# One of each head's thirty-two score additions moves from GpSimd to TensorE

## The chip, the cores and the metric

The kernel runs on one core of one Trainium2 chip. The metric is the device time of the whole program in microseconds (us); lower is better. Engines are named as the profile names them: PE is TensorE (PEld its weight loads), ACT ScalarE, DVE VectorE, POOL GpSimd, SP the SyncE queue that issues transfers.

## The reference, cut to what matters

The program is a small vision tower: a tokenizer, a state-space layer, a layer that the change concerns, a filter layer and a layer of experts. The layer concerned builds each token's key and value, for each of 8 heads, out of a table with 64 x 64 entries. Each of two factors has 64 scores per token; an entry's score is the sum of one score of the first factor and one of the second; the 16 best sums go through a softmax, and their table rows are added with those weights. Causal attention follows.

```
q = (x @ Wq_pk).reshape(b, n, P, HEADS, DIM_KEY).transpose(2, 0, 1, 3, 4)
sim = jnp.einsum('pbnhd,pkhd->pbnhk', q, pk_keys)
scores, idx = jax.lax.top_k(sim, PK_TOPK)
...
score = (scores[0][..., :, None] + scores[1][..., None, :]).reshape(b, n, HEADS, PK_TOPK * PK_TOPK)
final_scores, pk_idx = jax.lax.top_k(score, FINAL_TOPK)
...
k = jnp.einsum('bnhk,bnhkd->bnhd', kv_scores, keys_table[ind])
v = jnp.einsum('bnhk,bnhkd->bnhd', kv_scores, values_table[ind])
```

## The kernel before, in words

The kernel gathers nothing by index. For each head it finds the token's cut (the 16th best sum), subtracts it from the first scores, forms **all** 4096 sums, and gives each sum the weight exp(sum) where the sum is not negative and 0 elsewhere. A matmul of the table with these weights gives keys and values at once. There are 769 distinct tokens (padded to 770 columns), taken in two halves of 384 and 386 columns (`SPLIT`).

A head's 4096 sums are done in 32 **chunks** of 128 rows (`c` from 0 to 31). Row (i, j) of chunk `c` is first score i plus second score 2c + j. A chunk passes through five stations, each on its own engine with a queue in program order:

- SP, `spread` (lines 335 to 343): a transfer copies two rows of second scores from device memory to all 128 partitions of one of 8 slots of `sp_sb` (`NS`). Slot `c % 8` is free once the addition that read it is done (`dp_ready`).
- POOL, `add` (lines 499 to 504): one 128 x 770 addition of the slot and of `s0r`, the first scores with each row doubled, into one of 4 slots of `d_sb` (`ND`). It waits for the transfer and for the weighing of four chunks earlier (`w_ready`).
- ACT, `exps` (lines 697 to 702): exp of each half into PSUM bank 0 or 1 (`ps[:, 0]`, `ps[:, 1]`). Each bank is used again for the next chunk, so it waits for the weighing of the chunk before.
- DVE, `weigh` (lines 1043 to 1048): (sum >= 0) times exp, each half, into one of 4 slots of `w_sb` (`NW`). It waits for the matmul of four chunks earlier (`w_used`).
- PE, `gather` (lines 1415 to 1427): one matmul for each half, table block by weights, accumulated over the head's 32 chunks in PSUM banks 4 and 5. One matmul of this program in 32 bits shows as two MATMUL records, so a chunk has four.

The order of each queue is written out by hand: the main loops run over heads `h` and chunks `c`, and other work hangs on chosen chunks. On PE: the attention of head h-1 in two halves a = 0, 1, at c = 16a plus 0 (`queries`, every second head), 3 (`key_scores`), 7 (`values`), 11 (`turn_probs`) and 13 (`output`); and at c = 24 and 25 `turn_first`, which transposes the next head's first scores into PSUM banks 2 and 3. On ACT: `prob_exps` at 16a + 8, `values_out` at 16a + 10, `probs_out` at 16a + 13 (it waits for `turn_probs`), and `first_out` at c = 27 and 28, which copies banks 2 and 3 into `s0r` and counts `s0_out`. On DVE: `mask_scores` at 16a + 5 (it waits for `key_scores`), and the search for the best scores of later heads (`prepare`).

At a change of head, DVE does `weigh(h+1, 0)` and then `normed_kv(h)` (lines 1050 to 1062): it waits for the last matmul of head h (`acc0_done`, then `w_used`) and reads banks 4 and 5. PE's `gather(h+1, 0)` waits for that read (`acc_read`), since it overwrites the banks. After the last head comes a tail with the rest of attention, the filter and the experts.

Of the kernel before, what the change touches and what calls it, by code (L numbers as in the profile page):

```python
# [19 lines left out]
ALU = mybir.AluOpType  # L20
# [21 lines left out]
H = 8  # L42
# [77 lines left out]
sp0 sp1 sp2 sp3 sp4 sp5 sp6 sp7 dp_ready e_ready w_ready w_used acc0_done acc_read  # L120
# [13 lines left out]
def tower(nc, xT, tokp, p64, p128, const, sel, pkw, table, wqo, fir, moe, moe_w, out):  # L134
    with ExitStack() as ctx:
# [183 lines left out]
        @block.sync  # L319
        def _(sp):  # L320
            for dst, src, done in (
                (x_sb[:], xT, s.in_x), (p64_sb[:], p64, s.in_p64), (tokp_sb[:], tokp, s.in_tokp), (pkw_sb[:], pkw, s.in_keys),
                (wqo_sb[:], wqo, s.in_wqo), (moe_sb[:], moe, s.in_moe), (fir_sb[:], fir, s.in_fir),
            ):
                sp.dma_start(dst, src).then_inc(done, 16)

            for g in range(NTG):
                sp.dma_start(tab_sb[:, g].rearrange("p c k -> p (c k)"), table[g].rearrange("(j i) c k -> i j (c k)", j=2)).then_inc(tab_in[g], 16)

            def store_second(p):  # L330

                sp.wait_ge(s.unit_out, SECOND_OUT[p])
                sp.dma_start(s1d[p, :, 0:WIDE], s1f[:, p]).then_inc(s.s1_stored, 16)

            def spread(h, c):

                sp.wait_ge(s.dp_ready, nth(h, c))
                if c == 0 and h % 2 == 0:
                    sp.wait_ge(s.s1_stored, 16 * (h // 2 + 1))
                at = h * NK + 2 * c  # L340
                src = s1d.rearrange("a p n -> (a p) n")[at:at + 2]
                sp.dma_start(sp_sb[:, c % NS], src[:, 0:WIDE].unsqueeze(0).broadcast_to([NK, 2, WIDE])
                             ).then_inc(sp_in[c % NS], 16)

            def store_z(h):

                sp.wait_ge(s.z_out, h + 1)
                if h:
                    sp.wait_ge(s.z_in, 16 * h)
                sp.dma_start(zd[:, 0:CLS].rearrange("a (n t) -> (a n) t", n=NTILE), zt[0:NTILE]).then_inc(s.z_stored, 16)  # L350
                sp.dma_start(zd[:, CLS:FLAT], zt[NTILE:NTILE + 1, h:h + 1]).then_inc(s.z_stored, 16)

            def spread_z(h):
                sp.wait_ge(s.z_stored, 32 * (h + 1))
                if h:
                    sp.wait_ge(s.acc_read, 2 * h + 2)
                sp.dma_start(zb[:, 0:FLAT], zd[:, 0:FLAT].broadcast_to([128, FLAT])).then_inc(s.z_in, 16)

            def next_table(h, g):

                sp.wait_ge(s.w_used, NW + (h - 1) * 2 * CH + (g + 1) * GRP)
                sp.dma_start(tab_sb[:, g].rearrange("p c k -> p (c k)"),
                             table[h * NTG + g].rearrange("(j i) c k -> i j (c k)", j=2)).then_inc(tab_in[g], 16)

            def expert_weights(i):
                if i == 0:
                    sp.wait_ge(s.s1_stored, 16 * (H // 2))
                sp.dma_start(moew[:, i], moe_w[:, i]).then_inc(s.in_moe_w, 16)

            sp.wait_ge(s.even_ready, 1)  # L370
            store_second(0)
            for h in range(H):
                for c in range(2 * CH):
                    spread(h, c)
                    g = c // GRP
                    if c % GRP == 0 and c < CH and h > 0:
                        next_table(h, NTG // 2 + g)
                    if c % GRP == 0 and c >= CH and h < H - 1:
                        next_table(h + 1, g - NTG // 2)
                    if c == Z_STORE_AT:  # L380
                        store_z(h)
                    if c == Z_LOAD_AT:
                        spread_z(h)
                    if h == 0 and c == NS:
                        store_second(1)
                    if h == 1 and c in (0, NS):
                        store_second(2 + c // NS)
                    if h == MOEW_AT and c % 6 == 3 and c // 6 < 5:
                        expert_weights(c // 6)

            for a, (lo, hi) in enumerate(HALF_T):
                sp.wait_ge(s.out_ready, a + 1)
                sp.dma_start(out[:, lo:hi], rest[:, lo:hi]).then_inc(s.out_done, 16)
            sp.wait_ge(s.out_done, 32)

        @block.gpsimd
        def _(pool):
# [88 lines left out]
            pool.sem_inc(s.dp_ready, NS)  # L486
# [9 lines left out]
            pl(nc.gpsimd.memset(firw[:, FARS:NEARS, 1], 0.0))  # L496
            nc.gpsimd.tensor_copy(firw[0:D, 0, 0], fir_sb[0:D, PAIRS + 1 + D:PAIRS + 1 + 2 * D]).then_inc(s.fir_w, 1)

            def add(h, c):
                pool.wait_ge(sp_in[c % NS], 16 * (h * (2 * CH // NS) + c // NS + 1))  # L500
# [4 lines left out]

            for h in range(H):
                for c in range(2 * CH):
                    add(h, c)

            pool.wait_ge(s.s1_stored, 16 * (H // 2))  # L510
            nc.gpsimd.memset(xpad[:, :, 0:FAR + 1], 0.0).then_inc(s.pad_ready, 1)
# [8 lines left out]
        def _(act_):  # L520
# [95 lines left out]
            def first_out(h, half):  # L616

                act.wait_ge(s.s0_done, 2 * h + half + 1)
                if half == 0 and h > 1:
                    act.wait_ge(s.dp_ready, NS + (h - 1) * 2 * CH)  # L620
                lo, hi = SPLIT[half]
                nc.scalar.copy(s0r[:, h % 2, lo:hi], ps[:, 2 + half, 0:hi - lo]).then_inc(s.s0_out, 1)  # L622

# [185 lines left out]
        def _(dve_):  # L809
# [414 lines left out]
        def _(pe_):  # L1224
# [190 lines left out]
            def gather(h, c):  # L1415
# [203 lines left out]
            for h in range(H):  # L1619
                for c in range(2 * CH):  # L1620
# [132 lines left out]
```

## Time and profile before

| | |
|---|---|
| median of 3 runs | 559.0 us (557.06, 559.0, 564.17) |
| the profiled execution | 558.46 us, span 556.7 us, mean granted clock 0.959 |
| busy time, share of span | PE 533.9 us (96%), PEld 314.4 (56%), DVE 426.0 (77%), ACT 380.4 (68%), POOL 446.2 (80%) |
| HBM read | 123.43 MB |

The span runs from the first instruction to the last; about 1.8 us of the profiled execution's time lie around it. The loop over heads runs from 60.2 us (the first addition) to 487.6 us (the last table matmul starts). In the span's 40 slices the granted TensorE clock is 9 tenths or more in all slices of the loop. A PE record's length includes the pipeline, so records of neighbours overlap: the distance from start to start is what a matmul takes from the engine.

### The profile page before, as it was taken

What the parts mean: (1) busy time and instruction counts of PE and PEld (TensorE: products, weight loads), DVE (VectorE), ACT (ScalarE), POOL (GpSimd) and SP (SyncE); (2) the same over time, 40 slices, a digit from 0 to 9 for tenths busy, and PEclk for the clock granted to TensorE, in tenths of its full rate; (3) what the DMA queues carried; (4) which work ended last, traced back from release to release, by engine and by line L of the source; (5) the groups of instructions that cost most, each with busy time, mean ns of one, the idle gap of its engine ahead of it and who ended that gap; (6) DMA issues with size and microseconds to landing.
All of it is one profiled execution on the core that took longest, in us unless ns stands there. A gap on an engine that the chain in (4) does not pass through costs nothing.

```text
span 556.7 us, 8494 instructions
## 1 busy us (share of the span) xinstructions
PE 533.9 (96%) x2110; PEld 314.4 (56%) x2110; DVE 426.0 (77%) x1544; ACT 380.4 (68%) x879; POOL 446.2 (80%) x349
## 2 busy tenths in 40 slices
PE   4999799999999999999999999999999999969997
PEld 3557455555565556555655565565556555656552
DVE  3357788979988998999799989988987867653213
ACT  3325476877887869687877787787778686751261
POOL 5830698999999999999999999999999999700000
PEclk9975799999999999999999999999999999978998
DMA  7001987888889989998889899888988987000000
GB/s 242 1 2 57 328 266 283 287 307 307 267 284 282 310 278 305 301 343 308 274 279 308 283 296 286 302 282 278 291 301 277 283 275 246 4 1 1 0 1 14
DMA packets 50017, 125.79 MB, mean 226 GB/s; under 512 B 5760, under 2 KB 6480, under 8 KB 49968
## 3 DMA queue, kind: packets, MB, share of 16 engines
q1 hardware_dynamic: 49680, 124.96, 69.0%
q8 instruction: 17, 0.28, 0.2%
q10 hardware_dynamic: 288, 0.30, 0.2%
q14 instruction: 32, 0.26, 0.2%
HBM read 123.43 MB, written 1.80 MB: 225 GB/s over the span
## 4 chain that ended last, share of the span: by engine, by line
PE 76%; DVE 14%; ACT 5%; issue 3%; POOL 1%; DMA 1%; SPq 0%; DVEq 0%; ACTq 0%; POOLq 0%
PE ps L1423 51%; DVE rings L1047 6%; PE ps L1541 3%; PE ps L1334 2%; ACT ps L701 2%; PE ps L1460 1%; PE ps L1457 1%; PE ps L1490 1%; PE ps L1264 1%; PE ps L1469 1%; PE ps L1576 1%; PE ps L1568 1%; PE ps L1439 1%; PE ps L1607 1%; PE ps L1371 1%
## 5 line engine op out<-in xcount | busy, mean ns | idle before, releaser
L504 POOL TENSOR_TENSOR rings<-sp_sb,s0t 128x770 f32<-128x770 f32 x256 | 420.5, 1695 | 20.4 <-ACT s0t L622 17.7
L1423 PE MATMUL ps<-rings,tab_sb 128*128 128x384 f32 (+1 forms) x1024 | 361.6, 498 | 4.7 <-issue 3.1
L701 ACT ACTIVATE ps<-rings,eps_sb 128x384 f32<-128x384 f32 (+1 forms) x512 | 278.6, 576 | 85.1 <-DVE rings L1047 75.0
L1047 DVE SCALAR_TENSOR_TENSOR rings<-rings,ps 128x384 f32<-128x384 f32 (+1 forms) x512 | 260.3, 549 | 53.2 <-ACT ps L701 45.9
L1423 PEld LDWEIGHTS ps<-rings,tab_sb 128*128 128x128 f32 x1024 | 183.2, 190 | 140.3 <-DVE rings L1047 37.8
L939 DVE MATCH_REPLACE8 zbc<-zbc,kv 128x64 f32<-128x64 f32 x96 | 19.1, 207 | 0.0
L1334 PE MATMUL ps<-m_sb,x 64*128 64x256 f32 x48 | 18.1, 526 | 0.1
L935 DVE MAX8 zbc<-kv 128x8 f32<-128x64 f32 x96 | 15.8, 211 | 2.7 <-ACT kv L592 2.6
L768 ACT ACTIVATE sp_sb<-ps,bn 128x386 f32<-128x386 f32 x16 | 10.4, 669 | 8.9 <-PE ps L1568 4.9
L943 DVE MAX8 zbc<-zbc 128x8 f32<-128x64 f32 x98 | 16.1, 212 | 0.0
L1541 PE MATMUL ps<-s0t 128*128 128x386 f32 x44 | 16.1, 501 | 0.0
L1334 PEld LDWEIGHTS ps<-m_sb,x 64*128 64x128 f32 x48 | 11.5, 257 | 6.6 <-issue 3.9
L678 ACT ACTIVATE a<-a,amax 65x193 f32<-65x193 f32 x32 | 14.1, 441 | 0.0
L1490 PEld LDWEIGHTS ps<-vw,pt 128*128 128x128 f32 x64 | 10.2, 206 | 6.5 <-ACT pt L687 2.7
L1264 PE MATMUL ps<-const_sb 128*128 128x384 f32 x20 | 13.4, 812 | 0.0
L1457 PEld LDWEIGHTS ps<-kvh,q_sb 64*128 64x128 f32 x64 | 8.3, 186 | 8.6 <-issue 8.6
L1460 PE MATMUL ps<-kvh,q_sb 64*65 64x193 f32 x64 | 13.0, 323 | 0.0
L1469 PEld LDWEIGHTS ps<-wqo_sb,kvh 64*128 64x128 f32 x64 | 8.3, 186 | 7.7 <-issue 7.7
L676 ACT ACTIVATE a<-a,amax 128x128 f32<-128x128 f32 x32 | 12.4, 387 | 0.2 <-DVE amax L1074 0.2
L592 ACT ACTIVATE kv<-ps,rinv 128x256 f32<-128x256 f32 x24 | 9.8, 462 | 3.6 <-PE ps L1334 3.6
L1490 PE MATMUL ps<-vw,pt 128*128 128x64 f32 x64 | 10.0, 282 | 2.3 <-ACT pt L687 2.3
L1091 DVE SCALAR_TENSOR_TENSOR rq<-ps,arec,rq 128x64 f32<-128x64 f32 x32 | 8.8, 275 | 4.2 <-PE ps L1494 4.1
(298 smaller groups left out, 543.5 us busy)
## 6 DMA issues: line engine op xcount, KB each, us to landing
sp_sb<-s1d SPq DMA_DIRECT2D x256, 385.0 KB, 4.5
tab_sb<-in_table SPq DMA_DIRECT2D x64, 256.0 KB, 4.9
zbc<-zd SPq DMA_DIRECT2D x8, 384.5 KB, 5.8
s1d<-s0t SPq DMA_DIRECT2D x4, 385.0 KB, 5.0
s0t<-in_moe_w SPq DMA_DIRECT2D x5, 256.0 KB, 5.3
zbc<-in_pkw SPq DMA_DIRECT2D x1, 256.0 KB, 4.5
wqo_sb<-in_wqo SPq DMA_DIRECT2D x1, 256.0 KB, 4.7
const_sb<-in_const ACTq DMA_DIRECT2D x1, 224.5 KB, 3.7
```

The source lines that it names most:

```text
L504: tt(d_sb[:, c % ND], sp_sb[:, c % NS], s0r[:, h % 2], ALU.add).then_inc(s.dp_ready, 1)
L701: nc.scalar.activation(ps[:, a, 0:hi - lo], d_sb[:, c % ND, lo:hi], ACT.Exp, bias=eps_sb[:, 2:3]).then_inc(s.e_ready, 1)
L935: last = nc.vector.max(top[:, f, n, 0:8], lists[f])
L939: last = nc.vector.match_replace(rest_sims[:, n, f], top[:, f, n, 0:8], lists[f], NEG)
L943: last = nc.vector.max(top[:, f, n, 8:16], rest_sims[:, n, f])
L1047: nc.vector.scalar_tensor_tensor(w_sb[:, c % NW, lo:hi], d_sb[:, c % ND, lo:hi], 0.0, ps[:, a, 0:hi - lo], ALU.is_ge, ALU.mult).then_inc(s ...
L1264: mm(ps[:, bank, 0:cols], ident, const_sb[:, 0:cols], start=True, stop=True)
L1334: last = mm(ps[:, bank, 256 * n:256 * n + 256].rearrange("p (k c) -> p k c", k=2), x2[:, lo:lo + TILE], m_sb[:].rearrange("d (k c) -> d k ...
L1423: last = mm(ps[:, 4 + a, 0:hi - lo], tab_sb[:, c // GRP, c % GRP], w_sb[:, c % NW, lo:hi], start=(c == 0), stop=(c == 2 * CH - 1))
L1460: last = mm(ps[0:n1, q + 1, b * T:(b + 1) * T], q_sb[:, h % 2, 2 * a + b, TILE:T], kvh[0:D, 2 * a + b], start=True, stop=True)
L1490: mm(ps[:, q + 1, b * D:(b + 1) * D], pt0[:, 2 * a + b], vw0[:, 2 * a + b], start=True, stop=True)
L1541: last = mm(ps[:, 2 + a, 0:2 * T], firw[:, k].rearrange("p s d -> p (s d)"), xpad[:, 2 * a:2 * a + 2, FAR - 2 * k:FAR - 2 * k + T], start= ...
```

## The change

The last chunk of each head, c = 31 (`PE_CH`), is no longer added by POOL. Instead:

- SP, `both_scores(h)`, at the place of `spread(h, 31)`: two transfers into the same slot of `sp_sb`, 64 undoubled rows of `s0r` on partitions 0 to 63 and all 64 rows of second scores on partitions 64 to 127.
- PE, `sums(h)`, after `gather(h, 26)` and whatever else hangs on chunk 26 (`PE_AT`): a matmul for each half of a constant 128 x 128 matrix `sel` of zeros and ones by that slot, into banks 2 and 3. It waits for both transfers and, in heads 0 to 6, for `s0_out` at 2h + 4, that is for both halves of `first_out(h + 1)`, which read these banks.
- ACT, `exps(h, 31)`: reads banks 2 and 3, writes `d_sb`. It waits for `sum_ready` alone. `exps(h + 1, 0)` waits for the weighing of chunk 30 and no longer for that of chunk 31, as banks 0 and 1 are not used in between.
- DVE, `weigh(h, 31)`: reads the sums from banks 2 and 3 and the exps from `d_sb`.
- POOL, before the loop: two copies build `sel` in the place of a parameter tile that is used up. In the loop a head has 31 additions (`ADDS`) instead of 32. The transfer of chunk (h + 1, 7) waits for `sum_ready` instead of an addition, for its slot.

```
+PE_CH, PE_AT = 2 * CH - 1, 26
+ADDS = 2 * CH - 1
...
+        def summed(eng, h, c):
+            if c == PE_CH:
+                eng.wait_ge(s.sum_ready, h + 1)
+            else:
+                eng.wait_ge(s.dp_ready, h * ADDS + c + 1)
...
+            def both_scores(h):
+                summed(sp, h, PE_CH - NS)
+                sp.wait_ge(s.s0_out, 2 * h + 2)
+                slot = PE_CH % NS
+                sp.dma_start(sp_sb[0:NK, slot], s0r[0:128:2, h % 2]).then_inc(s.pair_in, 16)
+                sp.dma_start(sp_sb[NK:128, slot], s1d.rearrange("a p n -> (a p) n")[h * NK:(h + 1) * NK, 0:WIDE]).then_inc(s.pair_in, 16)
...
             for h in range(H):
                 for c in range(2 * CH):
-                    add(h, c)
+                    if c != PE_CH:
+                        add(h, c)
...
             def exps(h, c):
-                act.wait_ge(s.dp_ready, NS + nth(h, c))
+                summed(act, h, c)
+                g = 2 * (h * 2 * CH + c)
                 for a, (lo, hi) in enumerate(SPLIT):
-                    act.wait_ge(s.w_ready, 2 * (h * 2 * CH + c) + a + 2 * ND - 1)
...
+                    if c == PE_CH:
+                        nc.scalar.activation(d_sb[:, c % ND, lo:hi], ps[:, 2 + a, 0:hi - lo], ACT.Exp,
+                                             bias=eps_sb[:, 2:3]).then_inc(s.e_ready, 1)
+                    else:
+                        act.wait_ge(s.w_ready, g + a + 2 * ND - (1 if c or not h else 3))
...
+                    sums, exps = d_sb[:, c % ND, lo:hi], ps[:, a, 0:hi - lo]
+                    if c == PE_CH:
+                        sums, exps = ps[:, 2 + a, 0:hi - lo], sums
...
+            def sums(h):
+                if h == 0:
+                    pe.wait_ge(s.sel_ready, 1)
+                pe.wait_ge(s.pair_in, 32 * (h + 1))
+                if h < H - 1:
+                    pe.wait_ge(s.s0_out, 2 * h + 4)
+                for a, (lo, hi) in enumerate(SPLIT):
+                    last = mm(ps[:, 2 + a, 0:hi - lo], sel, sp_sb[:, PE_CH % NS, lo:hi], start=True, stop=True)
+                last.then_inc(s.sum_ready, 1)
...
                         if c == S0_AT[half] and h < H - 1:
                             turn_first(h + 1, half)
+                    if c == PE_AT:
+                        sums(h)
```

## Rows read from the trace of the kernel before

**Rows 1.** The page: costliest groups; busy us, mean ns of one, idle before.
```profile
L504 POOL TENSOR_TENSOR rings<-sp_sb,s0t 128x770 f32<-128x770 f32 x256 | 420.5, 1695 | 20.4 <-ACT s0t L622 17.7
L1423 PE MATMUL ps<-rings,tab_sb 128*128 128x384 f32 (+1 forms) x1024 | 361.6, 498 | 4.7 <-issue 3.1
L701 ACT ACTIVATE ps<-rings,eps_sb 128x384 f32<-128x384 f32 (+1 forms) x512 | 278.6, 576 | 85.1 <-DVE rings L1047 75.0
```

**Rows 2.** Timeline of POOL from 130 us on: start us, us, instruction, count.
```profile
136.89 346.50 POOL L504 TENSOR_TENSOR rings<-sp_sb,s0t 128x770 f32<-128x770 f32 x211 [0.44 <-DVE rings L1047]
```

**Rows 3.** Busy time by engine in one head, 269 to 321 us.
```profile
269.00:321.00 52.00, 51.76 (x207) 30.35 (x206) 48.04 (x177) 40.81 (x96) 52.00 (x32) 1.00 0.90 288
```

**Rows 4.** The waits: who for whom, us in total, times, longest us.
```profile
ACT ps L701 <- DVE rings L1047: 75.0, 155, 2.9
...
PEld ps L1423 <- DVE rings L1047: 37.8, 123, 1.0
POOL rings L504 <- ACT s0t L622: 17.7, 1, 17.7
...
ACT ps L701 <- POOL rings L504: 8.9, 13, 1.8
```

**Rows 5.** Timeline of ACT at the start of head 4: the exps of chunk 0.
```profile
276.67 1.09 ACT L701 ACTIVATE ps<-rings,eps_sb 128x384 f32<-128x384 f32 x2 [0.60 <-POOL rings L504]
```

**Rows 6.** Timeline of POOL at the start of head 4: the addition of chunk 0.
```profile
273.26 1.81 POOL L504 TENSOR_TENSOR rings<-sp_sb,s0t 128x770 f32<-128x770 f32 x1
```

**Rows 7.** The instructions of line 1423: duration ns min/median/max, first and last start.
```profile
L1423 PE MATMUL ps<-rings,tab_sb x1024: 483/487/1007, 63.4 to 487.6; 128*128 128x384 f32 x86, 128*128 128x386 f32 x85
```

**Rows 8.** Timeline of PE, the last four chunks of head 0.
```profile
115.53 5.35 PE L1423 MATMUL ps<-rings,tab_sb 128*128 128x384 f32 x16
```

**Rows 9.** Timeline of DVE at the change from head 0 to head 1.
```profile
120.31 0.56 DVE L1056 TENSOR_TENSOR kvh<-ps,zbc 128x384 f32<-128x384 f32 x1 [1.55 <-issue]
```

**Rows 10.** Timeline of PE at the change from head 3 to head 4.
```profile
278.03 1.13 PE L1423 MATMUL ps<-rings,tab_sb 128*128 128x384 f32 x3
279.35 0.56 PE L1423 MATMUL ps<-rings,tab_sb 128*128 128x384 f32 x1 [0.18 <-DVE kvh L1056]
```

**Rows 11.** Timeline of PE in head 3: chunk 26, and `turn_probs` after chunk 27.
```profile
269.69 1.56 PE L1423 MATMUL ps<-rings,tab_sb 128*128 128x384 f32 x4
...
272.39 0.27 PE L1481 MATMUL ps<-const_sb,a 128*128 128x128 f32 x1
```

**Rows 12.** Timeline of ACT in head 3, chunks 25 to 28, lines 622 and 701.
```profile
266.29 1.07 ACT L701 ACTIVATE ps<-rings,eps_sb 128x384 f32<-128x384 f32 x2
...
270.06 0.48 ACT L622 COPY s0t<-ps 128x384 f32<-128x384 f32 x1
270.43 1.09 ACT L701 ACTIVATE ps<-rings,eps_sb 128x384 f32<-128x384 f32 x2
271.45 0.48 ACT L622 COPY s0t<-ps 128x386 f32<-128x386 f32 x1
```

**Rows 13.** Timelines of PE (chunk 26) and ACT (second `first_out`) in head 4.
```profile
321.64 1.56 PE L1423 MATMUL ps<-rings,tab_sb 128*128 128x384 f32 x4
...
323.31 0.48 ACT L622 COPY s0t<-ps 128x386 f32<-128x386 f32 x1
```

**Rows 14.** Timelines of PE (chunk 26) and ACT (second `first_out`) in head 0.
```profile
112.50 1.56 PE L1423 MATMUL ps<-rings,tab_sb 128*128 128x384 f32 x4
...
112.61 0.48 ACT L622 COPY s0t<-ps 128x386 f32<-128x386 f32 x1
```

**Rows 15.** SP's timeline in head 3, and the page's DMA line, median us to landing.
```profile
258.41 3.80 SPq L342 DMA_DIRECT2D sp_sb<-s1d  x3
...
sp_sb<-s1d SPq DMA_DIRECT2D x256, 385.0 KB, 4.5
```

**Rows 16.** Timeline of ACT in head 3, chunk 29: `probs_out`, then the exps of chunk 30.
```profile
273.05 0.37 ACT L685 COPY pt<-ps 128x256 f32<-128x256 f32 x1
...
273.63 1.10 ACT L701 ACTIVATE ps<-rings,eps_sb 128x384 f32<-128x384 f32 x2
```

More of the change, by code:

```diff
@@ L119 @@
 s1_stored settled even_ready
-sp0 sp1 sp2 sp3 sp4 sp5 sp6 sp7 dp_ready e_ready w_ready w_used acc0_done acc_read
+sp0 sp1 sp2 sp3 sp4 sp5 sp6 sp7 dp_ready pair_in sel_ready sum_ready e_ready w_ready w_used acc0_done acc_read
 tab0 tab1 tab2 tab3 tab4 tab5 tab6 tab7
@@ L277, in settle @@
             eng.sem_inc(s.settled, 1)
-        def nth(h, c):
-            return h * 2 * CH + c + 1
+        def summed(eng, h, c):
[3 more added lines that the diff above has]
+                eng.wait_ge(s.dp_ready, h * ADDS + c + 1)
+        sel = p128_sb[:, C128["CriT"]:C128["end"]]
         firw = part(s0t[:], [128, NEARS, 2, D], stage=1)
@@ L335, in spread @@
             def spread(h, c):
-                sp.wait_ge(s.dp_ready, nth(h, c))
+                if h or c >= NS:
+                    summed(sp, *((h, c - NS) if c >= NS else (h - 1, c - NS + 2 * CH)))
                 if c == 0 and h % 2 == 0:
@@ L373, in _ @@
                 for c in range(2 * CH):
-                    spread(h, c)
+                    if c == PE_CH:
+                        both_scores(h)
+                    else:
+                        spread(h, c)
                     g = c // GRP
@@ L485, in _ @@
             nc.gpsimd.memset(s1f[:, :, FLAT:WIDE], 0.0).then_inc(s.even_ready, 1)
-            pool.sem_inc(s.dp_ready, NS)
             nc.gpsimd.memset(rqa[:], 1.0)
@@ L497, in _ @@
             nc.gpsimd.tensor_copy(firw[0:D, 0, 0], fir_sb[0:D, PAIRS + 1 + D:PAIRS + 1 + 2 * D]).then_inc(s.fir_w, 1)
+            pool.wait_ge(s.ssm_wc, 1)
+            pl(nc.gpsimd.tensor_copy(sel[0:NK].rearrange("p (i j) -> p i j", j=2), ident[0:NK, 0:NK].unsqueeze(2).broadcast_to([NK, NK, 2])))
+            pl(nc.gpsimd.tensor_copy(sel[NK:128].rearrange("p (i j) -> p i j", j=2),
+                                     ident[NK:128, NK + 2 * PE_CH:NK + 2 * PE_CH + 2].unsqueeze(1).broadcast_to([NK, NK, 2])))
+            pool.sem_inc(s.sel_ready, 1)
             def add(h, c):
-                pool.wait_ge(sp_in[c % NS], 16 * (h * (2 * CH // NS) + c // NS + 1))
+                per_head = len([x for x in range(c % NS, 2 * CH, NS) if x != PE_CH])
+                pool.wait_ge(sp_in[c % NS], 16 * (h * per_head + c // NS + 1))
                 pool.wait_ge(s.w_ready, 2 * (h * 2 * CH + c) + 2)
@@ L619, in first_out @@
                 if half == 0 and h > 1:
-                    act.wait_ge(s.dp_ready, NS + (h - 1) * 2 * CH)
+                    act.wait_ge(s.dp_ready, (h - 1) * ADDS)
                 lo, hi = SPLIT[half]
@@ L697, in exps @@
             def exps(h, c):
-                act.wait_ge(s.dp_ready, NS + nth(h, c))
+                summed(act, h, c)
+                g = 2 * (h * 2 * CH + c)
                 for a, (lo, hi) in enumerate(SPLIT):
-                    act.wait_ge(s.w_ready, 2 * (h * 2 * CH + c) + a + 2 * ND - 1)
-                    nc.scalar.activation(ps[:, a, 0:hi - lo], d_sb[:, c % ND, lo:hi], ACT.Exp,
-                                         bias=eps_sb[:, 2:3]).then_inc(s.e_ready, 1)
+                    if c == PE_CH:
+                        nc.scalar.activation(d_sb[:, c % ND, lo:hi], ps[:, 2 + a, 0:hi - lo], ACT.Exp,
+                                             bias=eps_sb[:, 2:3]).then_inc(s.e_ready, 1)
+                    else:
+                        act.wait_ge(s.w_ready, g + a + 2 * ND - (1 if c or not h else 3))
+                        nc.scalar.activation(ps[:, a, 0:hi - lo], d_sb[:, c % ND, lo:hi], ACT.Exp,
+                                             bias=eps_sb[:, 2:3]).then_inc(s.e_ready, 1)
             def residual_in():
@@ L1046, in weigh @@
                     dve.wait_ge(s.e_ready, 2 * (h * 2 * CH + c) + a + 1)
-                    nc.vector.scalar_tensor_tensor(w_sb[:, c % NW, lo:hi], d_sb[:, c % ND, lo:hi], 0.0, ps[:, a, 0:hi - lo],
-                                                   ALU.is_ge, ALU.mult).then_inc(s.w_ready, 1)
+                    sums, exps = d_sb[:, c % ND, lo:hi], ps[:, a, 0:hi - lo]
+                    if c == PE_CH:
+                        sums, exps = ps[:, 2 + a, 0:hi - lo], sums
+                    nc.vector.scalar_tensor_tensor(w_sb[:, c % NW, lo:hi], sums, 0.0, exps, ALU.is_ge, ALU.mult).then_inc(s.w_ready, 1)
             def normed_kv(h):
```

## The prediction

> **What bounds the kernel now.** I read the costliest groups first, then POOL's timeline, one head's busy times, the waits, and last PE's and DVE's timelines around a change of head. At first sight POOL is the limit: 256 additions, 420.5 us [rows 1], and from 136.89 us on 211 of them without a gap, 346.50 / 211 = 1.642 us each, 52.5 us a head [rows 2]. In head 3 to 4 POOL is busy 52.00 of 52.00 us, PE 51.76 [rows 3].
>
> But does anyone wait for POOL? ACT is charged 13 waits on it, 8.9 us, against 155 on DVE, 75.0 us [rows 4]. Take one of the 13: the exps of chunk (4, 0) start at 276.67 us [rows 5], while their addition had ended at 273.26 + 1.81 = 275.07 us [rows 6]. The sum had lain there for 1.6 us; the true releaser was the weighing of the chunk before, which frees the PSUM bank. So POOL is full, but it runs ahead of the others, as far as its four slots let it.
>
> The others set the pace. PE's own records overlap, so I take distances between starts. Sixteen records of line 1423 last 5.35 us from the first start to the last end [rows 8], a record is 0.487 us long [rows 7]: (5.35 - 0.487) / 15 = **0.324 us** from start to start. These are the last four chunks of head 0, and PE has no gap in them. DVE meanwhile has run out of work: before `normed_kv` it stands idle for 1.55 us and starts at 120.31 us [rows 9], when the first half of chunk 31 is out (its second record starts at 115.53 + 13 x 0.324 = 119.74 and ends at 120.23). In head 3 the last record starts at 278.03 + 1.13 - 0.487 = 278.67, so PE would be free at 279.00, and gets its next chunk at 279.35, released by `normed_kv` [rows 10]. So a head's end is a chain: PE works off chunks 27 to 31, DVE reads the banks, PE and DVE both start the next head from there. Nothing of POOL is in it. Whatever delays PE between chunk 26 and chunk 31 delays the next head.
>
> **The change part by part.** The sum is made against the profiled execution, 558.46 us, 0.5 us below the median of 559.0.
>
> *POOL loses 8 additions*, 8 x 1.643 = 13.1 us of its time (420.5 / 256 [rows 1]). Bounds: 0, if it stays ahead of the others as in rows 5 and 6, to -13.1, if it sets the pace. I take 0 by those rows. The two copies that build `sel` stand before the first addition, where POOL sat idle for 17.7 us until ACT's `first_out` [rows 4]; two of them are smaller than two additions (3.4 us), so 0, and at most 3.4 without that cover.
>
> *PE gains four records a head* of the same shape, in PE's queue ahead of chunk 27: 4 x 0.324 = 1.30 us, 8 heads: **+10.4 us**. Nothing covers it, since PE is on the chain there. The other end is 0, if PE's idle moments could take it in: its weight loads are charged 37.8 us of waiting for DVE in 123 pieces [rows 4], but 0.3 us each is about the time by which a load runs ahead of a matmul that is itself not late, so I count little of it as room.
>
> *PE gains a wait*, for the second `first_out`, and behind it in PE's queue stand chunks 27 to 31. When does PE come, when does ACT? In head 3 `turn_probs` starts at 272.39 after the four records of chunk 27, so PE finishes issuing chunk 26 at 272.39 - 4 x 0.324 = 271.09 [rows 11]. ACT's second `first_out` ends at 271.45 + 0.48 = 271.93 [rows 12]: PE is 0.84 us too early. In head 4, PE comes at 321.64 + 0.10 + 4 x 0.324 = 323.04 and ACT ends at 323.79: 0.75 us [rows 13]. (The 0.10 us is what a start after a break costs: four records take 1.56 us where 3 x 0.324 + 0.487 = 1.46 would do.) The heads alternate, since every second one has `queries`. ACT cannot come sooner: from 266.29 us on it is occupied almost without a gap, with the exps of 25 to 28, a `values_out` and two `first_out` [rows 12], and before that it hangs on `mask_scores`, which waits for PE's own `key_scores`; a later PE moves ACT with it. So the wait comes back in each head: 0.8 us, plus 0.10 for the new start, plus about 0.1 for the signal (`normed_kv` starts 0.08 after its matmul [rows 8, 9]): 1.0 us, heads 1 to 6: **+6.0 us**. Head 0 has none: ACT is done at 113.09, PE comes at 113.90 [rows 14]. Head 7 has no such wait. Bounds: 0 and, if ACT slips too, twice that.
>
> *SP* issues two transfers in place of one. Chunk 31's slot is free when addition 23 is done; addition (4, 0) starts at 273.26 [rows 6], so addition 23 ends 8 x 1.642 us earlier, about 260.1, and the second of SP's three issues between 258.41 and 262.21 is the one [rows 15]. With a second issue of at most 1.3 us (a third of 3.80) and 4.5 us to landing [rows 15] both halves are there by 266, 5 us before PE asks at 271.09. Cost 0; with that cover gone each further us would be a wait of PE. The transfer of chunk (h + 1, 7) now hangs on `sums`, at about 273, and its addition comes at 273.26 + 7 x 1.642 = 284.8: 0.
>
> *ACT and DVE* keep their number of instructions; only where they read and write is exchanged for chunk 31. ACT's copy out of PSUM (0.48 us [rows 12]) is no dearer than an exp into it (0.576 [rows 1]): 0, at most 0.1 a half, 1.6 us in all. That `exps(h + 1, 0)` waits for one weighing less helps DVE to reach `normed_kv` early, but PE is what that step then waits for; where it was not, as in head 4, 0.1 to 0.2 us come back: 3 heads, -0.5. In head 7 some 0.2 us of PE's waits go as well.
>
> **Sum:** 558.5 + 10.4 + 6.0 - 0.7 = 574.2; I say **574 us**, +2.7% on the median.
>
> **A rule weighed.** Row: in one head PE's records cover 51.76 of 52 us, its weight loads 30.35, POOL's additions 52.00 [rows 3]. The Trainium skill (Perfetto Trace Analysis, Identifying the Most-Contended Engine) says that occupancy names the engine to relieve, and that TensorE's room is judged by its weight-load share, not by matmul records. By that rule POOL binds at 100%, TensorE is at 58% and takes the sums for nothing; the sum would be that of the second rival below. By starts 0.324 us apart without a gap there is no room at that place, and the sum stays.
>
> **The rivals.**
> 1. *The wait vanishes.* If DVE and ACT get further ahead while PE is late, `first_out` is done when PE asks. For: their slots allow four chunks of lead. Against: `mask_scores` ties them to PE again at chunk 21. Then 558.5 + 10.4 - 0.7 = **568 us**.
> 2. *POOL is the bound after all*, the side of faster: 211 additions without a gap [rows 2] speak for it, rows 5 and 6 against. Each head becomes 1.643 us shorter: 558.5 - 13.1 = **545 us**. It decides if PE has at least 1.30 + 1.64 = 2.9 us of real idleness a head to give.
> 3. *PE has just room for the sums*, and the two nearly equal paces (52.5 us a head on both sides) hide one another: **559 us**. For: the 37.8 us of load waits. Against: rows 8 to 10.
> 4. *ACT slips further.* `probs_out` (chunk 29) waits for PE's `turn_probs`, which now comes 2.3 us later than ACT, so exps 30 and 31 shift too [rows 16]. I find PE still busy with chunks 28 and 29 and `output` until then; if not, another 1.0 to 1.5 us in six heads: **582 us**.
>
> **How the numbers follow.** The forecast has 0.62 (its own range 570 to 578), rival 1 has 0.17, rival 2 0.05, rival 3 0.09, rival 4 0.07. Two per cent, about what a measurement of this kernel can tell from no change, puts the bounds at 547.8 and 570.2. Slower: 0.60 of the forecast's 0.62 and rival 4, 0.67; within: rivals 1 and 3 and the rest of the forecast, 0.28; faster 0.05. The range takes in the forecast and rivals 1 and part of 4: **565 to 580**, with rivals 2 and 3 and the far part of 4 left out.
>
> **What would show it.** Right: `sums` preceded on PE by a wait of 0.7 to 1.1 us on ACT's line of `first_out` in six heads, its four records 0.324 apart, and a head of about 54.8 us instead of 52.5 from one `gather(h, 0)` to the next; POOL with waits on DVE between its additions, which it has not now. Wrong: POOL still without a gap and heads of 50.9 us (rival 2); no wait in front of `sums` (rival 1); heads of 52.5 us (rival 3); DVE waiting for ACT and PE for DVE in chunks 30 and 31 (rival 4).

## The result and the profile after

The changed kernel takes **582.05 us** (median of 4 runs, 576.64 to 582.61) against 558.03 us of the kernel before (4 runs, 556.85 to 564.17): a ratio of 1.0412, with a 95% interval of 1.0366 to 1.0458. The ratios here compare fast runs: a time of the kernel before that lies more than 1.5% above its fastest beside it is left out, which in the experiments holds for 8 of its 9 longest. The changed kernel is slower, as forecast, but by 24 us and not by 15: 582 lies above the forecast of 574 and above the range's end at 580. The profiled execution took 581.67 us, 23.21 more than the 558.46 of before. Cut at the table matmuls, the two traces differ so:

| stretch | before, us | after, us | more, us |
|---|---|---|---|
| start of the span to the first `gather` | 63.43 | 62.62 | -0.81 |
| head 0 | 58.21 | 60.55 | +2.34 |
| heads 1 to 7, to the end of the last `gather` | 366.26 | 381.09 | +14.83 |
| the tail after it | 68.77 | 75.62 | **+6.85** |
| around the span | 1.79 | 1.79 | 0 |

The last `gather` is taken to end 0.325 us after the start of its last record, when PE could take the next one; the record itself lasts 0.16 us longer.

Head 0's 2.34 are the 1.30 of its `sums` and 1.04 from its first nine chunks: a stretch at half of the granted clock lies around them, 10.2 us long where it was 6.8 before. (So not every slice of the loop stands at 9 tenths or more, as is said ahead of the prediction: the page of before has 7 tenths in the slice from 55.7 to 69.6 us.) Neither this 1.04 nor the 0.81 belongs to the change: the first nine chunks take 19.9 us in experiments 2, 3 and 8 too, which have no `sums`, and 18.9 in 4 and 9, which have them; and in its second profile (experiment 7) the kernel before reaches its first `gather` after 61.93 us. So the two mechanisms that the change puts into the loop are worth 14.83 + 1.30 = 16.1 us. The rest lies outside.

The page of the changed kernel, parts 1 and 5 (busy us, mean ns of one, idle before), answers [rows 1]: POOL has 8 additions fewer, 408.9 us instead of 420.5, and the new records of `sums` are line 1471.

```profile
PE 553.1 (95%) x2142; PEld 323.8 (56%) x2142; DVE 426.8 (74%) x1544; ACT 378.9 (65%) x879; POOL 435.1 (75%) x343
...
L530 POOL TENSOR_TENSOR rings<-sp_sb,s0t 128x770 f32<-128x770 f32 x248 | 408.9, 1683 | 44.8 <-DVE rings L1082 27.2
L1457 PE MATMUL ps<-rings,tab_sb 128*128 128x384 f32 (+1 forms) x1024 | 363.8, 499 | 4.5 <-issue 3.1
...
L1471 PE MATMUL ps<-sp_sb,p_sb 128*128 128x384 f32 (+1 forms) x32 | 12.1, 500 | 4.6 <-ACT s0t L649 4.6
```

The timeline of PE in the changed kernel (start us, us, instruction, count, wait before it), heads 3 to 5:

```profile
275.69 1.56 PE L1457 MATMUL ps<-rings,tab_sb 128*128 128x384 f32 x4
278.07 1.53 PE L1471 MATMUL ps<-sp_sb,p_sb 128*128 128x384 f32 x4 [0.82 <-ACT s0t L649]
279.44 1.46 PE L1457 MATMUL ps<-rings,tab_sb 128*128 128x384 f32 x4
...
287.66 2.85 PE L1457 MATMUL ps<-rings,tab_sb 128*128 128x384 f32 x8
...
342.48 2.86 PE L1457 MATMUL ps<-rings,tab_sb 128*128 128x384 f32 x8
```

The first row is chunk 26, the second `sums`, the third chunk 27. PE stands for 0.82 us in front of `sums` until ACT's `first_out` is done. From the start of `sums` to the start of chunk 27 pass 1.37 us, four records at 0.324 and the start after a break. The last two rows are the first chunks of heads 4 and 5: 342.48 - 287.66 = 54.82 us a head, where [rows 2] gave 52.5.

The waits of the changed kernel (who for whom, us in total, times, longest us), against [rows 4]:

```profile
POOL rings L530 <- DVE rings L1082: 27.2, 31, 2.4
...
ACT pt L712 <- PE ps L1528: 17.1, 8, 2.5
...
PE ps L1471 <- ACT s0t L649: 4.6, 6, 0.8
```

PE's wait is there in six heads, 4.6 us. POOL, which had no gap in [rows 2], now waits 31 times for DVE: relieved, it only stands longer. And ACT's `probs_out` waits for PE's `turn_probs`, as the fourth rival had it.

The tail is read from the busy times by stretch (start and end us; then length, and busy us with records of PE, PEld, DVE, ACT, POOL; then the granted TensorE clock, DMA share, GB/s). The kernel before:

```profile
488.00:495.00 7.00, 4.07 (x41) 3.25 (x40) 4.35 (x13) 4.24 (x21) 0.00 (x0) 0.96 0.00 0
495.00:502.00 7.00, 5.50 (x32) 5.01 (x33) 2.99 (x17) 3.14 (x10) 0.00 (x0) 0.50 0.00 1
502.00:509.00 7.00, 7.00 (x35) 4.28 (x34) 2.71 (x16) 1.90 (x6) 0.00 (x0) 0.81 0.01 2
...
532.00:539.00 7.00, 6.42 (x33) 3.65 (x33) 1.41 (x6) 4.27 (x9) 0.00 (x0) 1.00 0.01 2
539.00:546.00 7.00, 7.00 (x20) 3.76 (x20) 3.07 (x6) 3.44 (x7) 0.00 (x0) 0.76 0.00 0
546.00:553.00 7.00, 7.00 (x21) 2.39 (x20) 1.66 (x3) 1.17 (x2) 0.00 (x0) 1.00 0.06 14
```

The changed kernel; the tail starts 16.4 us later in its span:

```profile
511.00:518.00 7.00, 5.14 (x31) 4.91 (x32) 2.99 (x17) 3.50 (x12) 0.00 (x0) 0.56 0.01 4
518.00:525.00 7.00, 7.00 (x32) 4.29 (x31) 2.61 (x15) 1.19 (x4) 0.00 (x0) 0.71 0.00 0
...
546.00:553.00 7.00, 6.41 (x43) 4.19 (x41) 0.73 (x2) 4.95 (x9) 0.00 (x0) 0.99 0.01 2
553.00:560.00 7.00, 7.00 (x13) 3.22 (x14) 0.86 (x5) 2.54 (x6) 0.00 (x0) 0.50 0.00 0
560.00:567.00 7.00, 7.00 (x15) 4.19 (x14) 2.52 (x5) 1.99 (x4) 0.00 (x0) 0.50 0.00 0
567.00:574.00 7.00, 7.00 (x17) 2.14 (x17) 2.22 (x4) 1.93 (x3) 0.00 (x0) 0.79 0.00 0
```

Half of the granted clock is 1.2 GHz, all of it 2.4, and a stretch of 7 us at 0.76 stood for 2 x 0.24 x 7 = 3.4 us at the lower level. The last three rows of the kernel before hold no more than that. In the last four of the changed kernel it is 2 x 7 x (0.01 + 0.50 + 0.50 + 0.21) = **17.1 us**. Work takes twice as long at half the clock, so the difference costs (17.1 - 3.4) / 2 = 6.8 us, the whole of the tail's 6.85. An earlier stretch at the lower level, right behind the loop, is 10.2 us long in both: 2 x 7 x (0.04 + 0.50 + 0.19) and 2 x 7 x (0.44 + 0.29). What half the clock costs shows in a piece of work that both kernels have, the experts' gate. PE's timeline of the kernel before:

```profile
540.40 1.57 PE L1598 MATMUL ps<-gt,s0t 8*128 8x193 f32 x8
```

and of the changed kernel:

```profile
561.06 2.94 PE L1643 MATMUL ps<-gt,s0t 8*128 8x193 f32 x8
```

What PE did ahead of the fall is the same in both, many small records and a short wait for ACT (6.42 and 6.41 of 7 us busy). But the clock falls 3.2 us behind this stretch in the kernel before, and at its end in the changed kernel. The change touches nothing in the tail. The experiments ask two things: are the loop's 16 us the two terms of the sum, and whose are the 6.85?

### The profile page after: what moved, and what is told of

Its sections match the earlier page's. It is cut to its first block, busy times and chain, and to the rows that moved or that the text cites. A ratio compares the mean times of both kernels' runs of the same rounds, so it can differ in the third digit from the quotient of the medians.

```text
span 579.9 us, 8558 instructions
## 1 busy us (share of the span) xinstructions
PE 553.1 (95%) x2142; PEld 323.8 (56%) x2142; DVE 426.8 (74%) x1544; ACT 378.9 (65%) x879; POOL 435.1 (75%) x343
## 4 chain that ended last, share of the span: by engine, by line
PE 46%; DVE 27%; ACT 17%; issue 5%; POOL 4%; DMA 1%; DVEq 0%; ACTq 0%; SPq 0%; POOLq 0%
PE ps L1457 23%; DVE rings L1082 17%; ACT ps L733 10%; POOL rings L530 3%; PE ps L1586 3%; PE ps L1471 2%; ACT a L705 2%; PE ps L1298 2%; ACT a L703 2%; DVE zbc L971 2%; PE ps L1613 2%; PE ps L1368 1%; PE ps L1621 1%; DVE amax L1108 1%; DVE a L1104 1%
## 5 line engine op out<-in xcount | busy, mean ns | idle before, releaser
L530 POOL TENSOR_TENSOR rings<-sp_sb,s0t 128x770 f32<-128x770 f32 x248 | 408.9, 1683 | 44.8 <-DVE rings L1082 27.2
L733 ACT ACTIVATE ps<-rings,eps_sb 128x384 f32<-128x384 f32 x496 | 269.9, 577 | 86.8 <-DVE rings L1082 75.7
L1082 DVE SCALAR_TENSOR_TENSOR rings<-rings,ps 128x384 f32<-128x384 f32 x496 | 252.4, 550 | 66.4 <-ACT ps L733 61.1
L712 ACT COPY pt<-ps 128x256 f32<-128x256 f32 x16 | 5.9, 366 | 17.1 <-PE ps L1528 17.1
L1471 PE MATMUL ps<-sp_sb,p_sb 128*128 128x384 f32 (+1 forms) x32 | 12.1, 500 | 4.6 <-ACT s0t L649 4.6
L975 DVE MAX8 zbc<-zbc 128x8 f32<-128x64 f32 x98 | 16.1, 212 | 0.0
L1586 PE MATMUL ps<-s0t 128*128 128x386 f32 x44 | 16.1, 501 | 0.0
L1251 DVE TENSOR_TENSOR sp_sb<-sp_sb,ps 128x386 f32<-128x386 f32 x8 | 4.2, 555 | 11.9 <-PE ps L1643 9.4
```

Source lines behind the costliest of these rows:

```text
L530: tt(d_sb[:, c % ND], sp_sb[:, c % NS], s0r[:, h % 2], ALU.add).then_inc(s.dp_ready, 1)
L975: last = nc.vector.max(top[:, f, n, 8:16], rest_sims[:, n, f])
L1082: nc.vector.scalar_tensor_tensor(w_sb[:, c % NW, lo:hi], sums, 0.0, exps, ALU.is_ge, ALU.mult).then_inc(s.w_ready, 1)
L1471: last = mm(ps[:, 2 + a, 0:hi - lo], sel, sp_sb[:, PE_CH % NS, lo:hi], start=True, stop=True)
L1586: last = mm(ps[:, 2 + a, 0:2 * T], firw[:, k].rearrange("p s d -> p (s d)"), xpad[:, 2 * a:2 * a + 2, FAR - 2 * k:FAR - 2 * k + T], start= ...
```

## The experiments

**1. `sums` one chunk later.** The changed kernel with `PE_AT` at 27: `first_out` has more time, and the wait should go while the four records stay.

```
-PE_CH, PE_AT = 2 * CH - 1, 26
+PE_CH, PE_AT = 2 * CH - 1, 27
```

> The changed kernel with the sums asked for one chunk later (after chunk 27 and turn_probs instead of after chunk 26), so that ACT's first_out is long done when PE asks. Theory A (the loop's added time is 1.30 us of matmuls a head plus a wait of 0.85 us and a new start of 0.1 to 0.2 us in heads 1 to 6): a head from one first table matmul to the next falls from 54.83 to 53.8 us, the loop from 441.6 to about 435.5 us, the whole by 6 us if the tail runs as in the changed kernel. Rival B (ACT and DVE slip in chunks 29 to 31 because turn_probs comes late, and set the head): heads stay at 54.5 us or more.

Measured: 569.79 us (568.1 to 574.26), ratio to before 1.0217 (1.0134 to 1.0301). PE's timeline of this run, the same place in a head:

```profile
268.67 2.86 PE L1457 MATMUL ps<-rings,tab_sb 128*128 128x384 f32 x8
...
271.82 1.51 PE L1471 MATMUL ps<-sp_sb,p_sb 128*128 128x384 f32 x4
273.18 2.75 PE L1457 MATMUL ps<-rings,tab_sb 128*128 128x384 f32 x8
```

Chunks 26 and 27 run as one piece, `sums` follows without a wait, and the next chunk comes 1.36 us after its start. A head takes 53.8 us; heads 1 to 7 take 375.19 us, 5.9 less than in the changed kernel (forecast for the wait: 6.0). What is left against the kernel before is 8.93 us, 1.28 a head. The wait could be had back, the records not. The profiled execution (570.53 us) is 11.1 us shorter than the changed kernel's, and the other 5.2 are not the wait's: 5.0 of them lie ahead of the first `sums`, as head 0 reached its tenth chunk in 16.02 us instead of 19.93 and began 1.1 us sooner. The tail was the long one, 75.34 us.

**2. The wait alone.** The kernel before, with nothing but PE's wait for the second `first_out` after chunk 26, so POOL still does all additions.

```
                     if c == S0_AT[half] and h < H - 1:
                         turn_first(h + 1, half)
+                    if c == 26 and h < H - 1:
+                        pe.wait_ge(s.s0_out, 2 * h + 4)
```

> The kernel before with one wait added and nothing else: PE waits after chunk 26, in heads 0 to 6, for both halves of the next head's first_out, with no matmul behind it. Theory A: heads 1 to 6 take 0.8 to 1.0 us longer each, the loop 424.5 + 5 to 6 = about 430 us, the whole about +1%. Rival C (a wait of under 1 us is taken in by idle moments of PE, which come to more than that in each head): loop 424.5 us, no change.

Measured: 568.38 us (565.83 to 572.85), ratio 1.0164 (1.0077 to 1.0251). PE's timeline:

```profile
273.35 1.56 PE L1423 MATMUL ps<-rings,tab_sb 128*128 128x384 f32 x4
275.64 1.56 PE L1423 MATMUL ps<-rings,tab_sb 128*128 128x384 f32 x4 [0.73 <-ACT s0t L622]
```

Chunk 27 starts 2.29 us after chunk 26, where it was 1.40 before, and its own start after a break delays what follows by another 0.10: 0.99 us in this head, 0.90 in those that alternate with it. Heads 1 to 7 take 371.98 us, 5.72 more than before. The first two experiments put the same price on the wait, from both sides. The tail was long here too, 75.7 us, and this kernel has no `sums` and no change in POOL.

**3. POOL's relief alone.** The kernel before, with the last addition of each head cut to 2 of its 770 columns; the other sums of that chunk are left out of the computation.

```
-                tt(d_sb[:, c % ND], sp_sb[:, c % NS], s0r[:, h % 2], ALU.add).then_inc(s.dp_ready, 1)
+                n_ = WIDE if c < 2 * CH - 1 else 2
+                tt(d_sb[:, c % ND, 0:n_], sp_sb[:, c % NS, 0:n_], s0r[:, h % 2, 0:n_], ALU.add).then_inc(s.dp_ready, 1)
```

> The kernel before with POOL's last addition of each head cut to 2 of its 770 columns (the sums of chunk 31 are left out, ACT and DVE work on what the slot held), all else as before: POOL's relief alone. Theory A (POOL is full but sets no pace): no change, loop 424 to 425 us, heads 52.5 us. Rival D (POOL sets the pace of the kernel before): heads 51.1 us, the loop 8 x 1.4 = 11 us shorter, -2%.

Measured: 558.64 us (554.15 to 563.97, 10 runs), ratio 0.9982 (0.9946 to 1.0018). Heads 1 to 7 take 366.32 us, 0.06 from before. POOL's timeline of this run:

```profile
268.50 3.46 POOL L505 TENSOR_TENSOR rings<-sp_sb,s0t 128x770 f32<-128x770 f32 x3
272.58 8.44 POOL L505 TENSOR_TENSOR rings<-sp_sb,s0t 128x770 f32<-128x770 f32 x5 [0.62 <-DVE rings L1048]
```

The chain of additions without a gap in [rows 2] is broken: POOL waits 0.62 us for DVE to free a slot, and the head is no shorter. A row that is busy from end to end [rows 3] was not the bound. The Trainium skill (Perfetto Trace Analysis, Identifying the Most-Contended Engine) would have the engine with the highest occupancy relieved first. By this run that was worth nothing, and the measurement decides.

**4. The changed kernel kept warm behind the loop.** Some of the kernel's own filler matmuls (`keep_busy(n, bank)`, n matmuls of constants into a free bank) are added where PE is thin in the tail: nine stand there where the kernel had three, so six are new, and not three as the expectation counts.

```
-            keep_busy(1, 4)
+            keep_busy(3, 4)
             for a in range(2):
                 turn_probs(H - 1, a, TAIL_BANK[a])
+                keep_busy(2 - a, 4)
                 output(H - 1, a, TAIL_BANK[a])
-            keep_busy(2, 4)
+            keep_busy(1, 4)
...
             layer2(1)
+            keep_busy(1, 7)
             layer2(2)
             gate_logits()
+            keep_busy(1, 7)
             layer2(3)
```

> The changed kernel with seven filler matmuls of 384 columns (three more than it has there already) moved or added where PE waits in the tail: three before and three between the two turns of the last head's probabilities, and two among the second expert layer and the gate's logits. Theory E (the 6.9 us that the tail took longer in the changed kernel are the granted clock: 17.1 us at half instead of 3.4 us): the clock stays up in the second stretch, the tail falls from 75.6 to about 69 us, the whole to about 575 us. Rival F (the tail is longer for another reason): the tail stays at 75 us or grows by the 1 to 2 us of the added matmuls.

Measured: 576.13 us (573.08 to 577.53), ratio 1.0311 (1.0233 to 1.0389). Busy times of its tail:

```profile
504.00:511.00 7.00, 6.34 (x47) 4.28 (x45) 3.66 (x10) 5.96 (x24) 0.00 (x0) 1.00 0.00 1
511.00:518.00 7.00, 6.44 (x50) 4.23 (x48) 5.24 (x29) 2.15 (x8) 0.00 (x0) 1.00 0.01 2
...
546.00:553.00 7.00, 7.00 (x20) 3.33 (x20) 0.86 (x5) 2.42 (x5) 0.00 (x0) 0.60 0.00 0
553.00:560.00 7.00, 7.00 (x15) 4.27 (x14) 1.78 (x4) 1.54 (x3) 0.00 (x0) 0.50 0.00 0
560.00:567.00 7.00, 6.86 (x18) 2.23 (x16) 2.95 (x6) 2.49 (x4) 0.00 (x0) 0.92 0.00 0
```

Heads 1 to 7 are as in the changed kernel (381.12 us). The stretch behind the loop is gone: the clock stays at 1.00 in the first two rows. But the second, disputed one is still there, 2 x 7 x (0.40 + 0.50 + 0.08) = 13.7 us, in spite of the two fillers ahead of it, so theory E's forecast (clock up, tail about 69 us) did not come. The tail is 70.83 us long, 4.8 shorter. Of the clock's share, 10.2 / 2 = 5.1 us come from the place that was not in dispute and (17.1 - 13.7) / 2 = 1.7 from the second stretch, less what the added matmuls cost. The cause of the 6.85 us was not reached.

**5. The kernel before with the same fillers** (the same lines in its own file).

> The kernel before with the filler matmuls of e4_after_warm in the same places of its tail, the loop untouched. Theory E (the tail's length is set by how long the granted clock is at half): the stretch at half clock at the tail's start goes, as it did in e4_after_warm, and 3 us with it; the added matmuls cost 1 to 2 us: heads 1 to 7 stay at 366.3 us, the tail 65 to 71 us, the whole 1 to 3 us below the kernel before, a version ahead of both. Rival: the added matmuls cost as much as the clock gives back, no change.

Measured: 555.3 us (550.66 to 556.71, 12 runs) against 556.86: ratio 0.9965 (0.9934 to 0.9996), a little ahead of both kernels, by less than the 2% that counts as a change here. Busy times of its tail:

```profile
496.00:504.00 8.00, 7.44 (x60) 5.21 (x60) 5.55 (x32) 3.01 (x9) 0.00 (x0) 1.00 0.01 2
...
539.00:546.00 7.00, 7.00 (x17) 2.77 (x17) 4.01 (x8) 2.67 (x4) 0.00 (x0) 0.76 0.00 0
```

The first stretch is gone here too, and the second is the short one, 3.4 us. The tail takes 65.65 us, 3.1 less than before, heads 1 to 7 the same (366.28). It is the one version found that beats both, by a third of a per cent.

**6. The changed kernel once more**, to see whether the long tail is an accident of one profile.

> The changed kernel once more, as it is. Theory G (the parts of head 0 and of the tail that fall into half clock differ from execution to execution of one and the same program, by up to 4 us and 7 us): heads 1 to 7 take 381.1 us again, the times spread over 571 to 583 us, and their median comes down towards 576 to 579 us. Rival H (the longer tail belongs to the changed kernel): the tail is 75.6 us again and the times stay at 580 to 583 us.

Measured: 580.31 us (579.31 to 582.3, 6 runs), ratio 1.0437 (1.0398 to 1.0476). Busy times of its tail:

```profile
546.00:553.00 7.00, 6.41 (x37) 4.35 (x37) 1.07 (x4) 4.24 (x8) 0.00 (x0) 0.91 0.00 0
553.00:560.00 7.00, 7.00 (x12) 2.42 (x10) 0.51 (x3) 2.97 (x6) 0.00 (x0) 0.50 0.00 0
560.00:567.00 7.00, 7.00 (x16) 4.48 (x16) 2.88 (x6) 2.02 (x3) 0.00 (x0) 0.50 0.00 0
567.00:574.00 7.00, 7.00 (x19) 2.35 (x19) 1.86 (x4) 1.34 (x2) 0.00 (x0) 0.87 0.01 2
```

17.1 us again, tail 75.55 us. Theory G's spread and its lower median did not come, rival H's times did: of ten runs of this kernel nine took 579.3 to 582.6 us, one 576.64. As far as two profiles and ten times tell, the long tail is the rule in it.

**7. The kernel before once more**, one look.

> The kernel before once more, as it is, for a second profile of it. Theory G: heads 1 to 7 take 366.3 us again; head 0 up to its chunk 9 takes 16, 19 or 20 us and the tail 68.8 or 75.5 us, not necessarily as in the first profile. Rival H: head 0 and tail as in the first profile, 18.9 and 68.8 us.

Measured: 563.62 us. Heads 1 to 7 took 366.3 us as ever, but the tail 75.37:

```profile
532.00:539.00 7.00, 6.83 (x27) 4.51 (x28) 0.86 (x5) 2.25 (x6) 0.00 (x0) 0.66 0.01 2
539.00:546.00 7.00, 7.00 (x16) 3.69 (x14) 0.00 (x0) 2.78 (x5) 0.00 (x0) 0.50 0.00 0
546.00:553.00 7.00, 7.00 (x13) 2.87 (x13) 4.18 (x8) 2.69 (x4) 0.00 (x0) 0.62 0.00 0
```

The unchanged program has the long tail as well, 2 x 7 x (0.34 + 0.50 + 0.38) = 17.1 us, in this execution. Its times fall into two groups accordingly: of the 47 runs of it that stood beside the experiments 38 took 553.89 to 559.94 us and 9 took 563.27 to 565.86. That the upper group is the long tail is an inference, as only this execution, at 563.62 us, has a profile. By it, what the change did to the tail is to make the rare case the usual one. Rival H of experiment 6, that the long tail belongs to the changed kernel alone, is refuted.

**8. The loop lengthened, nothing else.** If the tail's clock depends on when the tail begins, 2.6 us of filler work at the end of the kernel before's loop should bring the long tail; if it depends on what the change does, the cost is 2.6 us. Eight records, after chunk 26 of the last head:

```
+                    if c == 26 and h == H - 1:
+                        pe.wait_ge(s.s0_out, 2 * H)
+                        keep_busy(4, 2)
```

> The kernel before with four filler matmuls of 384 columns on PE at chunk 26 of the last head alone (eight records, 8 x 0.324 = 2.6 us): the loop ends 2.5 us later and nothing else is changed; the tail begins at another place against the points at which the granted clock may step. Theory P (how long the tail's second stretch at half clock lasts depends on where the tail falls against these points, and so on the length of the loop, of whatever kind the added work is): most executions get the long tail of 75.4 us that few of the kernel before have; median 566 to 568 us. Rival H (the long tail belongs to the sums or to the work they move): the tail stays at 68.8 us in most, median 559.5 to 561 us.

Measured: 567.81 us (565.33 to 569.4), ratio 1.018 (1.0141 to 1.0218), 9.5 us above the median of before beside it (558.35). Busy times of its tail:

```profile
539.00:546.00 7.00, 7.00 (x25) 3.79 (x25) 0.86 (x5) 2.50 (x6) 0.00 (x0) 0.58 0.00 0
546.00:553.00 7.00, 7.00 (x15) 4.25 (x15) 1.56 (x4) 1.50 (x3) 0.00 (x0) 0.50 0.00 0
553.00:560.00 7.00, 7.00 (x15) 2.60 (x15) 2.62 (x5) 2.69 (x4) 0.00 (x0) 0.70 0.00 0
```

17.1 us, tail 75.6: 2.6 us of work and 6.8 us of clock make 9.4. All six runs lie at 565 us or more, where 13 of the 17 of before beside them lie below 560. A kernel without any part of the change has got the whole of its tail.

**9. The changed kernel with 1.3 us more work**: the same lines with `keep_busy(2, 2)`.

> The changed kernel with two filler matmuls of 384 columns on PE at chunk 26 of the last head (1.3 us), so that its loop ends later still. Theory P: the tail comes back to the place that it has in the kernel before, most executions get the short tail of 68.8 us, and the whole falls by about 5 us to 574 to 576 us although work is added. Rival H: the whole grows to 582 us.

Measured: 575.54 us (571.59 to 579.89), ratio 1.0317 (1.0263 to 1.0372), about 5 us **below** the 580.31 of experiment 6 in spite of the added work. (The two stood on different chips; against the kernel before beside each, the ratios are 1.0317 and 1.0437, and their intervals do not meet.) Busy times of its tail:

```profile
553.00:560.00 7.00, 7.00 (x21) 3.40 (x21) 0.86 (x5) 3.62 (x7) 0.00 (x0) 0.69 0.00 0
560.00:567.00 7.00, 7.00 (x17) 4.01 (x16) 3.07 (x6) 2.19 (x5) 0.00 (x0) 0.57 0.00 0
567.00:574.00 7.00, 6.99 (x20) 2.25 (x19) 1.66 (x3) 0.64 (x1) 0.00 (x0) 1.00 0.06 14
```

A third length: 2 x 7 x (0.31 + 0.43) = 10.4 us by these rounded rows (10.2 in the trace's clock record), tail 71.67, 3.95 shorter than in the changed kernel's profile. The direction is theory P's, but not the short tail of 68.8 us that it forecast. The profiled execution took 578.92 us; the faster ones have no profile, so the 5 us are not traced to the tail alone.

**10. The kernel before with 1.3 us more work**: the same lines as in 9.

> The kernel before with two filler matmuls of 384 columns at the same place (1.3 us), halfway to e8_before_fill4. Theory P: a mixture, the long tail in more executions than in the kernel before and fewer than in e8_before_fill4, median between 558 and 566 us. Rival H: median 558.5 to 559.5 us.

Measured: 558.18 us (556.25 to 563.27, 12 runs), ratio 1.0037 (1.0003 to 1.007). Busy times of its tail:

```profile
532.00:539.00 7.00, 7.00 (x28) 3.70 (x27) 0.86 (x5) 3.33 (x7) 0.00 (x0) 0.75 0.01 2
539.00:546.00 7.00, 7.00 (x15) 4.20 (x14) 2.51 (x5) 1.99 (x4) 0.00 (x0) 0.52 0.00 0
```

The same middle length of 10.2 us and the same tail, 71.67, as in 9. Here the execution had won 2.9 us in head 0 (16.03 us to its tenth chunk, 18.89 before), so the whole stood still, which by itself tells nothing apart. Nor do the times: 3 of 12 lie above 562 us, and of the kernel before beside it 4 of 17, where theory P forecast more. What tells is that 9 and 10 have the same tail with different loops ahead of it.

The clock records of the profiles add what the times cannot. Ten profiles have the same work in the tail (before, after, and all experiments but 4 and 5). In them the clock first falls 5.5 and 5.9 us after the last `gather` where the second stretch is 10.2 us long (experiments 10 and 9), 6.5 and 6.6 us after it where it is 3.4 (before, experiment 3), and 6.9 to 7.7 us after it where it is 17.1 (the other six, the kernel before in experiment 7 at 6.9 among them). So the length goes with the place of the clock's first fall in the tail, in kernels of either kind. No run set this place on purpose.

## Why the prediction was right and where it failed

**What bounds the loop: right, as to POOL and the end of a head.** POOL is full and yet not the bound; its relief is worth 0 (experiment 3), as the exps that found their sums already lying there said [rows 5, 6].

**Sums, +10.4 us: right.** Four records at 0.324 us, in every head, covered by nothing: from `sums` to chunk 27 pass 1.37 us with the break and 1.30 in heads 0 and 7, and experiment 1 shows the same 1.36 without the wait.

**The wait, +6.0 us: right.** Chunk 27 starts 2.36 or 2.26 us after chunk 26's four records in turn, of which 1.30 are the sums: 1.06 and 0.96, six heads, 6.06 us. Taken away it gave 5.9 us, alone it cost 5.72. It comes back in each head as argued: `first_out` ends 0.84 or 0.74 us after PE is ready, to the same hundredths as before [rows 11 to 13]. The first rival (the wait vanishes, 568) is refuted; so is the third (PE has room, 559), and the second (545).

**The small gains, -0.7: measured -0.3.** Heads 1 to 7 grew by 14.83, and 6.06 + 7 x 1.30 = 15.16. What came back is 0.17 us early in head 1 and 0.15 in head 7, not the 0.1 to 0.2 in three heads.

**SP, ACT, DVE at 0: nothing in the runs against it.** The two transfers were never what PE waited for: its wait at `sums` names ACT. ACT's pair of exps for chunk 31 (line 729, the last row of the next fence) lasts 1.04 us, the others 1.09; and from PE's chunk 30 to 31 it is 1.35 us in both kernels, so DVE's weighing out of banks 2 and 3 holds nobody up.

**The fourth rival: its sign came, its price did not.** `probs_out` does wait for `turn_probs`, up to 2.5 us and 17.1 us in all, where it was 2.1 us before. ACT's timeline of the changed kernel:

```profile
277.44 0.48 ACT L649 COPY s0t<-ps 128x386 f32<-128x386 f32 x1
...
281.39 0.37 ACT L712 COPY pt<-ps 128x256 f32<-128x256 f32 x1 [2.49 <-PE ps L1528]
...
283.00 1.04 ACT L729 ACTIVATE rings<-ps,eps_sb 128x384 f32<-128x384 f32 x2
```

But from chunk 27 to chunk 30 PE takes 5.26 us, as before (5.27): it had `output` and chunks 28 and 29 to do in the meantime, and ACT caught up. That this rival's 582 us is what was measured is a coincidence of numbers: its 1.0 to 1.5 us a head are not in the heads.

**The step that failed** is the first line of the sum: "The sum is made against the profiled execution, 558.46 us". Everything outside the loop was carried over as a constant, with the granted clock that this one execution happened to have. The loop's terms gave 574.2; with 6.85 for the tail, 1.04 for head 0, -0.81 for the earlier start and 0.4 by which the loop's terms came out larger it is the 581.67 of the profile. There was no term, no bound and no rival for the granted clock, though the page's clock row had low slices behind the loop, and the three times of before (557.06, 559.0, 564.17) had a spread of 7 us, as large as the two tails are apart. So the range ended at 580, where a long tail on the forecast's loop is 574.2 + 6.8 = 581.

What stays open: why the tail falls where it does. In six profiled executions (the changed kernel's two, experiments 1, 2, 7 and 8) the second fall came 47.8 to 48.7 us after the last `gather` and lasted 17.1 us; in the first profile of before and in experiment 3 it came 54.3 to 54.4 us after it and lasted 3.4; in experiments 9 and 10 it came 49.9 to 50.3 us after it, for 10.2. The work of PE there is the same in all ten. The runs show that the long tail needs no part of the change, and that with 1.3 or 2.6 us of work ahead of the tail other lengths come; the rule by which they do stays open.

## What to carry to other kernels

Ask of a full engine whether anyone waits for it: here one with 52.00 busy us in 52 could be relieved for nothing, while a matmul on the chain that ends a head costs its start-to-start time in full, and a new wait in a queue costs what stands behind it, every time round. Do not carry the parts outside the loop over as a constant: if they hold stretches at a lower granted clock, a loop that is longer or shorter by a few us can move these, and that goes into the range with the price that the rows give, about half the length of the stretch. A spread of the times of before in two groups is the hint to look for it.

## What the runs showed of the hardware

The granted clock in the same 70 us of unchanged work took three courses, with a second stretch at 1.2 GHz of 3.4, 10.2 or 17.1 us, and a fourth, 13.7 us, with fillers in the tail. With 2.6 us of work added ahead of it one kernel took 9.5 us more, and with 1.3 us added the other took about 5 less. In the changed kernel the clock fell the second time at the end of 7 us in which PE was busy for 6.41. The Trainium skill (TensorE: Matmul & The Clock Gate, What's actually happening) says that the same kernel meets the lower level with a number of matmuls that changes from run to run. The two profiles of the unchanged kernel agree with that, with tails of 68.77 and 75.37 us. It also puts the price of the ramp, the matmuls at the lower level at a kernel's start, below 1% of a typical span. Here the tail's two stretches, which are not at the start, cost (10.2 + 17.1) / 2 = 13.7 us, 2.4% of 579.9, and the difference between two courses is 6.8 us, 1.2%.

Fillers behave unevenly: a few matmuls right behind the loop removed the first stretch in both kernels and, after their own cost, shortened the kernel before's tail by 3.1 us, while two of them close ahead of the second one did not remove it.
